# Ending the conv key sort one turn early, in the turned layout, and starting the message gathers on the source indices alone

**Profiler page.** The page is one execution under the profiler, slowest core; times in us unless marked ns, Lnnn a source line. Parts: engine busy times, 40 slices in busy tenths (PEclk is TensorE's granted clock), DMA queues, the critical chain, the costliest instruction groups (busy, mean ns, idle before and its releaser), DMA issues.

```text
span 2810.2 us, 35151 instructions
## 1 busy us (share of the span) xinstructions
PE 2136.3 (76%) x10305; PEld 1637.8 (58%) x10305; DVE 2041.7 (73%) x4324; ACT 934.0 (33%) x2608; POOL 1816.5 (65%) x1799
## 2 busy tenths in 40 slices
PE   0774677777776666666668999899988899999358
PEld 0333455455554544544447888777777777777256
DVE  8588877777777777777766467676667777777574
ACT  4641233333333333333336222222222222222155
POOL 0000777777777776666655777777777777777560
PEclk9986778888888899999995999999999999999669
DMA  5331333333333333333334112222222221111334
GB/s 173 115 118 47 92 101 103 104 107 105 104 105 104 107 109 105 105 104 105 104 107 144 36 41 58 46 46 46 46 46 46 51 48 38 23 23 23 127 114 166
DMA packets 149596, 238.26 MB, mean 85 GB/s; under 512 B 44008, under 2 KB 109276, under 8 KB 149152
## 3 DMA queue, kind: packets, MB, share of 16 engines
q0 software_dynamic: 69728, 120.10, 18.1%
q1 hardware_dynamic: 79680, 115.90, 12.0%
HBM read 175.39 MB, written 60.45 MB: 84 GB/s over the span
## 4 chain that ended last, share of the span: by engine, by line
POOL 39%; PE 18%; DVE 17%; issue 16%; DMA 6%; ACT 3%; ACTq 1%; DVEq 0%; POOLq 0%
POOL work L552 36%; DMA work<-messages,work 6%; PE ps L1535 6%; PE ps L1474 5%; DVE work L725 4%; DVE acc L610 3%; DVE acc L611 2%; PE ps L1752 2%; POOL first_target_terms L569 2%; ACT acc L1316 1%; PE ps L1602 1%; PE ps L1487 1%; ACT acc L1246 1%; PE ps L1735 1%; DVE x_sb L776 1%
## 5 line engine op out<-in xcount | busy, mean ns | idle before, releaser
L552 POOL DMA_INDIRECT work<-messages,work x832 | 885.7, 1065 | 570.2 <-DVE signal_word L711 278.7
L552 POOL DMA_INDIRECT work<-gat_rows,work x832 | 821.7, 988 | 253.6 <-issue 253.6
L1535 PE MATMUL ps<-work 128*128 128x256 f32 x1664 | 558.9, 440 | 155.7 <-DMA work<-messages,work 117.8
L1316 ACT ACTIVATE acc<-work 128x256 f32 x832 | 346.6, 417 | 793.3 <-DVE work L725 732.8
L725 DVE SCALAR_TENSOR_TENSOR work<-work,ps 128x256 f32<-128x256 f32 x831 | 397.2, 478 | 251.6 <-PE ps L1535 226.9
L1535 PEld LDWEIGHTS ps<-work 128*128 128x128 f32 x1664 | 311.2, 212 | 313.7 <-DMA work<-messages,work 210.1
L1380 ACT ACTIVATE work<-ps,b_col 128x128 f32<-128x128 f32 x784 | 224.1, 369 | 657.4 <-PE ps L1474 657.2
L1474 PEld LDWEIGHTS ps<-acc,work 128*128 128x128 f32 x3136 | 399.9, 200 | 55.0 <-issue 7.9
L1474 PE MATMUL ps<-acc,work 128*128 128x128 f32 x3136 | 399.2, 283 | 0.0
L1680 PE MATMUL ps<-work 128*128 128x256 f32 x1568 | 372.0, 380 | 0.8 <-ACT work L1380 0.8
L1705 PE MATMUL ps<-hrow,work 128*128 128x400 f32 (+1 forms) x768 | 302.5, 514 | 80.0 <-DVE work L1026 80.0
(11 more groups left out here) (293 smaller groups left out, 2460.4 us busy)
## 6 DMA issues: line engine op xcount, KB each, us to landing
experts_out<-work SPq DMA_DIRECT2D x37, 512.0 KB, 2.7
work<-experts_out SPq DMA_DIRECT2D x37, 512.0 KB, 6.1
work<-messages,work POOLq DMA_INDIRECT x832, 2.8
work<-gat_rows,work POOLq DMA_INDIRECT x832
work<-x_n_t SPq DMA_DIRECT2D x98, 128.0 KB, 2.1
running_sums<-work SPq DMA_DIRECT2D x16, 768.0 KB, 4.6
x_n_t<-acc SPq DMA_DIRECT2D x49, 128.0 KB, 1.8
messages<-acc SPq DMA_DIRECT2D x49, 128.0 KB, 1.7
```

The source lines that it names most:

```text
L552: gp.indirect_dma_start(out=dest, out_offset=None, in_=table, in_offset=bass.IndirectOffsetOnAxis(ap=column, axis=0)).then_inc(arrived, 16)
L1316: A(acc[:, bass.ds(at, D)], run[n % R_RING], ACT.Copy).then_inc(conv_kept, 1)
L1535: M(ps[:, 5 + n % BANKS, 0:D], oh[n // G % 2][:, n % G * P:(n % G + 1) * P], rows[n % ROWS_RING], start=True, stop=True).then_inc(conv_psu ...
```

**Timings so far.**

| what | value |
|---|---|
| time, median of 3 | 2804.92 us (2801.25 to 2808.64) |
| profiled execution's own time | 2811.98 us |
| its span | 2810.2 us |
| busy: PE, DVE, ACT, POOL | 76%, 73%, 33%, 65% |
| last turn of the conv sort, eight transposes (L1487) | from 263.97, 1.97 us |
| an exchange of the sort (L610 or L611, 128 x 512 f32) | 0.69 us |
| a reduction over 128 x 784 f32 elsewhere (L1034), mean | 970 ns |
| POOL busy with L552, 300 to 400 us / 1100 to 1200 us | 79.01 us / 69.59 us |
| granted TensorE clock, stretches of 100 us from 300 to 1000 us | 0.80 to 0.89 |
| granted TensorE clock, each from 1000 to 1400 us | 1.00 |

**Task.**

```python
xn = layernorm(x)                                  # x: 6250 x 256
w0_features, w1_features = xn @ w0, xn @ w1
messages = w1_features[edge_src]                   # 100000 rows of 256
neighbours = segment_sum(messages, edge_dst, 6250)
x = x + relu(w0_features + neighbours) + linear_attention(xn)
x = x + routed_experts(layernorm(x), graph_attention_scores)   # 131072 edges, a second sort and gather
```

**Patch.** The conv sort returns right after the last exchange across partitions (L657 and L658), with the keys still in the turned layout, where a tile's 128 keys lie in one column in no particular order. The source indices and the targets within the block are read from that SBUF buffer. The last turn's transposes stay, but ScalarE doesn't copy their halves out; VectorE takes the maximum of each tile's 128 keys from them, and the tile's block from that. The sorted keys' own transposes, the exchange after the last turn and the six stages behind it are gone. POOL waits for `sources_ready`, which comes with the source indices, in place of `conv_sorted`.

```diff
--- before.py
+++ after.py
@@ -317,6 +317,7 @@
         dve_step = sem("dve_step")
         c_srt = Sort(*c_sort, sem("conv_keys_out"), sem("conv_keys_turned"), sem("conv_keys_half"))
         g_srt = Sort(*g_sort, sem("gat_keys_out"), sem("gat_keys_turned"), sem("gat_keys_half"))
+        sources_ready = sem("sources_ready")
         last_ready, last_spread, conv_sorted = sem("last_ready"), sem("last_spread"), sem("conv_sorted")
         a_stats, mean_ready, var_ready, std_ready, norm_ready = (sem(n) for n in (
             "a_stats", "mean_ready", "var_ready", "std_ready", "norm_ready"))
@@ -555,7 +556,7 @@
 
             for k in range(4):
                 pool.wait_ge(a_stored[k], 48 * ((NB + 3 - k) // 4))
-            pool.wait_ge(conv_sorted, 1)
+            pool.wait_ge(sources_ready, 1)
             for n in range(CONV_NT):
                 if n >= ROWS_RING:
                     pool.wait_ge(conv_psum, n - ROWS_RING + 1)
@@ -656,6 +657,8 @@
                     st.settle()
                     V.tensor_tensor(to_lo, lo_, hi_, ALU.min).then_inc(srt.out, 1)
                     V.tensor_tensor(to_hi, lo_, hi_, ALU.max).then_inc(srt.out, 1)
+                    if q == QD and srt is c_srt:
+                        return
                     yield
                     yield
                     order_turned(srt, srt.buffer(stage), P // 2, 2 * q, True)
@@ -684,12 +687,7 @@
                     do(V.reciprocal(rstd[:], std[:]))
                     V.tensor_tensor(nbias[:], nmean[:], rstd[:], ALU.mult).then_inc(norm_ready, 1)
 
-            final = c_srt.buffer(SORT_STAGES)
-            V.memset(signal_word[:], 0.0).then_inc(c_srt.out, 1)
-            last8 = final.bitcast(I32).rearrange("p (k l) -> p k l", l=P)[:, :, P - 1]
-            do(V.tensor_scalar(last_i, last8, SRC_BITS + 7, 63, ALU.logical_shift_right, ALU.bitwise_and))
-            V.tensor_scalar(last_f, last_i, float(NB - 1), None, ALU.min).then_inc(last_ready, 1)
-
+            keys = c_srt.buffer(TURNS[-1][1])
             kb = W // P // 2
 
             def in_tile_order(ap):
@@ -698,9 +696,14 @@
             def tiled(ap):
                 return ap.rearrange("q (p k) -> q p k", k=W // P)
 
-            dve.wait_ge(c_srt.turned, 4 * QD + 1)
-            keys_t = in_tile_order(ps[:, 6:8, :].bitcast(I32))
-            do(V.tensor_scalar(tiled(cidx), keys_t, IDS, None, ALU.bitwise_and))
+            dve.wait_ge(c_srt.out, 4 * QD)
+            keys_t = keys.bitcast(I32).rearrange("q (k p) -> q p k", p=P)[:, 0:CONV_NT // (W // P)]
+            V.tensor_scalar(tiled(cidx), keys_t, IDS, None, ALU.bitwise_and).then_inc(sources_ready, 1)
+            dve.wait_ge(c_srt.turned, 4 * QD)
+            do(V.tensor_reduce(last_f.rearrange("p (j b) -> p b j", b=2),
+                               ps[:, 0:2, :].rearrange("p b (j x) -> p b j x", x=P), AX.X, ALU.max))
+            do(V.tensor_scalar(last_i, last_f.bitcast(I32), SRC_BITS + 7, 63, ALU.logical_shift_right, ALU.bitwise_and))
+            V.tensor_scalar(last_f, last_i, float(NB - 1), None, ALU.min).then_inc(last_ready, 1)
             do(V.tensor_scalar(tiled(low_i), keys_t, SRC_BITS, P - 1, ALU.logical_shift_right, ALU.bitwise_and))
             do(V.tensor_copy(dlo, low_i))
             dve.wait_ge(last_spread, 1)
@@ -1286,7 +1289,8 @@
             for t in range(EARLY_BLOCKS):
                 block_a(t)
             for i in range(2 * QD):
-                evict_turn(c_srt, i)
+                if i + 1 < 2 * QD:
+                    evict_turn(c_srt, i)
                 for t in range(EARLY_BLOCKS + i * PER_TURN, min(EARLY_BLOCKS + (i + 1) * PER_TURN, NB)):
                     block_a(t)
 
@@ -1514,11 +1518,6 @@
                 turn_keys(c_srt, i)
                 for t in range(EARLY_BLOCKS + i * PER_TURN, min(EARLY_BLOCKS + (i + 1) * PER_TURN, NB)):
                     block_a(t)
-            final = c_srt.buffer(SORT_STAGES)
-            pe.wait_ge(c_srt.out, 4 * QD + 1)
-            for k in range(W // P):
-                ins = T(ps[:, 6 + k // 4, k % 4 * P:(k % 4 + 1) * P], final[:, k * P:(k + 1) * P], ident[:])
-            ins.then_inc(c_srt.turned, 1)
             pe.wait_ge(last_ready, 1)
             pe.wait_ge(a_w_ready, NB)
             for k in range(W // P):
```

**Outcome.** Change in run time: -0.55%.

The changed kernel takes 2792.56 us (median of 8 runs, 2788.97 to 2796.92) where the kernel before takes 2808.59 us (8 runs, 2801.25 to 2813.76): a ratio of 0.9945 with a 95% interval of 0.9932 to 0.9959. By the ratio that is 15.4 us less, between 11.5 and 19.1 us (the two medians differ by 16.0). The profiled execution has a span of 2790.5 us where that of before has 2810.2.

A forecast was written before the change was run, and what follows sets the result against it. POOL was taken as the limit in the first stretch, compute from 1000 us on, inheriting POOL's shift. So 2804.9 - 19.2 = 2785.7, predicted as 2786 us, range 2779 to 2795.

The forecast's parts named there:

- the rival: Start of the loop: only the compute side's 10 us earlier start counts, giving 2795 us; no chance of its own stated.
- when the sources are ready: End of conv sort: source indices ready at about 265.6, POOL starting at about 266.5, 19.2 us earlier.
- the rest of the setup moves by 10 us only: Remaining setup after the conv sort: signal to the other engines at about 274.7 instead of 284.72, 10 us earlier.
- POOL is the limit up to about 1000 us, so its shift counts and not that of compute: Message gathers: POOL runs without pause, so its whole 19 us counts; the compute-limited stretch from 1000 inherits it.
- the tiles that POOL has ahead are caught up with at no cost: Loop start: the others catch up with POOL's six or seven tiles ahead; the 16-tile ring does not fill before compute starts.
- The feared other side: Compute-limited stretch, 1000 to 1460: TensorE clock near 0.85 costs about 50 us, less 19: 2836; slower had chance 0.02.

**Why the prediction was right, and what is left of the difference.**

**The outcome.** 2786 us were predicted with a range of 2779 to 2795; 2792.56 were measured, 15.4 us under before (11.5 to 19.1), and 17.4 us under (13.8 to 21.1) when the changed kernel was run again. Forecast were 19.2. The time lies in the range and the direction is right. Of the 6.6 us between 2786 and 2792.56 the larger part is the starting value: the sum began at 2804.92, the median of three runs, and eight runs put the kernel before at 2808.59. From there the same sum gives 2789.4, and the rival, that only the 10 us of the compute side count, 2798.6. The range reached up to the rival's 2795, so the hit alone doesn't tell the two apart; the runs do.

**The main cause is POOL's earlier first gather.** In the profiles it moved from 285.69 to 266.00 us, 19.7 us, and the last of the 832 gathers moved by 20.3 us, the span by 19.7. It is shown by a run that took back POOL's own wait alone: with POOL waiting for `conv_sorted` as before, and everything else of the change kept, its first gather came at 275.56 and the kernel took 2800.69 us, 10.3 more than the changed kernel's 2790.40 beside it (7.3 by the ratios to before). The signal for the compute side came at 274.6 in both, and TensorE's first product 3.0 us later for want of landed rows, too little to account for the loss. The full sort of before with the new wait for POOL alone took 3.4 us less than before (0.8 to 5.9), for a first gather that the wait itself brings forward by 5.9.

**Step: when the sources are ready.** The prediction took the indices from the last cross-partition exchange, ready at 265.6, and POOL at 266.5. Measured: the operation took 0.89 us instead of 1.02 from PSUM, ended at 265.10, and POOL started 0.90 us later. Right, within 0.5 us, 0.3 of it because the sort ran that much earlier.

**Step: the rest of the setup moves by 10 us only.** Right: the signal moved from 284.72 to 274.61. The reduction took 1.22 us, as estimated, and the sixteen spreading matmuls 3.78 where 3.62 were taken (the terms given add up to 274.5 and not to the 274.7 stated). What the step left out is that TensorE's first product waited for landed rows before, and so moved by 13.0 us, from 288.89 to 275.86.

**Step: POOL is the limit up to about 1000 us, so its shift counts and not that of compute.** Right in the main: its gaps stayed at 0.3 us from 300 to 900 us, and from 300 to 600 us TensorE's weight loads waited 115.7 us for rows. The later stretch, where TensorE holds POOL up by as much as 1.8 us at a time, inherited the shift: 21.2 us at gather 520, 20.1 at gather 640, 20.3 at the last.

**Step not borne out as stated: the tiles that POOL has ahead are caught up with at no cost.** Eight gathers were issued before the first product, not six or seven, and the ring never filled. The seventeenth to the fortieth gather took 38.1 and 38.3 us in two profiles of the changed kernel and 35.6 before, which takes 2.5 to 2.7 us off the shift for a while: four of them had a one-hot comparison of VectorE beside them and took 1.8 us each, two did before. It isn't VectorE's load as such, 85% of that stretch against 84%, and with POOL started 9.6 us later VectorE was busy for 87% of it and the same gathers took 34.3 us. In one of the two profiles the lost time was made up by gather 120 (20.6 us ahead), in the other not (18.6). Subtracted from 19.2, such a loss would give about 16.6, between the measured 15.4 and 17.4; no run isolated it, and 19.2 itself lies only 0.1 us above the first interval and inside the second, so the shortfall has no cause that is shown.

**What stays open.** Holding the compute side back by 8.6 us, with POOL's start kept and the ring not full, cost 4.8 us by the medians (2795.16 against 2790.40), with overlapping intervals, while its profile, of the fastest of its five runs, has the last gather no later than the changed kernel's. Holding it back by 39 us cost 29.3 or 31.4 us at the last gather, by which profile of the changed kernel it is compared with, of which the full ring accounts for 26.9, and put the time 15.5 us over before instead of the 10 that POOL's stop at the full ring alone would give. So the start of compute isn't wholly free, though it is clearly not what sets the time. Gathers that fall beside VectorE's large operations are of the right kind for part of it; how much was not measured by itself.

**The feared other side did not come.** The prediction's strongest counter-case was a granted TensorE clock near 0.85 between 1000 and 1460 us, which would have made 2836. The windows of the changed kernel show a granted clock of 1.00 in each 100 us from 1000 to 1400, the upper of the two levels (2.4 GHz), as before, and over the last 100 us up to the last gather it was 0.97 in both kernels.

**What to carry to other kernels.**

When two engines enter a loop at different times, find the one that runs without a pause in the first long stretch: its start counts for most, and the other may come late for far less, as long as the ring between them doesn't fill (here some 10 us of POOL's start were worth 10.3 us by the medians and 7.3 by the ratios to before, and 8.6 us of the compute side's 4.8 by the medians). So give the limiting engine a signal of its own as soon as its own operands are there, instead of one that stands for the whole setup. Expect a shift to arrive a few us off its face value, since it also changes which operations fall beside each other. And take the starting value from enough runs: here the median of three was 3.7 us off, a quarter of the gain.

**What the runs showed of the hardware.**

The length of an indirect gather on POOL depends on what VectorE runs beside it. In the changed kernel, from 280 to 940 us, 466 gathers averaged 1.11 us. Worked out from the timeline by which operation of VectorE is under way in a gather's first 0.9 us (a gather can count in several groups):

```
beside                                        gathers   mean us
one-hot compare, 1024 wide (L717)                  90     1.31
second exchange of the second sort (L612)         150     1.18
running sum, 256 wide (L728)                      365     1.05
running sum and nothing else                       73     0.95
nothing                                            32     0.95
```

The running sum, which reads one operand from SBUF and one from PSUM, doesn't lengthen a gather: the 1.05 comes from what else ran beside it. The one-hot compare and the exchanges of the sort read both operands from SBUF. After the second sort is over, from 1000 to 1400 us, the mean falls to 0.98; beside the one-hot compare it is still 1.12, but single gathers there take from 0.94 to 1.93 us, by how the two lie in time. Over the 466 gathers the excess above 0.945 us adds up to 78 us, and over the 457 of before from 290 to 940 us to 78 us as well. So POOL's pace in its own stretch seems to be partly VectorE's doing, and the change left that as it was; no run here took those operations away.

The Trainium skill, "SBUF — State Buffer", section "SBUF: two separate sides", says that VectorE and GpSimd share one pair of ports as an exclusive lock, also for VectorE operations with two SBUF inputs against a GpSimd operation that reads SBUF, and that during a VectorE operation in a 2-port mode a DMA issued from POOL waits, since GpSimd can't write its descriptors. The trace agrees in kind: the gather that shares 1.00 us with the one-hot operation takes 0.88 us longer than one of 0.95, and 73 gathers beside the running sum alone aren't longer at all. That it is this lock was not tested by a run.
